# A long-convolution mixer with a six-block MLP: another front, plain fp32 downs for tile A of the first block, and moved low-half splits

## The chip, the cores and the metric

The kernel runs on the 8 cores of one Trainium2 chip, the same program on each, with no exchange between them. The time is in device microseconds, of the slowest core. Each core has TensorE (PE), VectorE (DVE), ScalarE (ACT), GpSimd (POOL), SyncE (SP, which here only issues loads) and 16 DMA engines.

## The reference, cut to what matters

```python
kv  = einsum('bhil,bhjl->bijhl', ctx, ctx)          # pairs of the 8 columns of a head
y   = irfft(rfft(kv, 2L) * rfft(kernel, 2L))[..., :L]  # causal convolution over 512
out = einsum('bijhl,bhil->bjhl', y + kv * D, layernorm(x))
x   = x + tanh(g_xattn) * out
r   = layernorm(x)
for i in range(6):
    r = gelu(r @ W1[i].T + B1[i]) @ W2[i].T + B2[i] + r
    if i < 5: r = layernorm(r) * LN_G[i] + LN_B[i]
return x + tanh(g_ffn) * r
```

x and ctx are (8, 256, 512); W1 is (6, 2048, 512), W2 (6, 512, 2048), all fp32.

## The kernel before

Each core has 256 rows as two tiles of 128, A and B. The work has two parts.

The front makes the mix. The context is turned on TensorE, VectorE and GpSimd multiply its pairs, `conv` multiplies them with shifted taps (`lags`), four heads or halves as 8 units, each with two results in PSUM. `products(unit)` on VectorE multiplies a unit with the turned, normalised x; `add_up(unit)` adds its 8 terms, on VectorE with one tensor_reduce or on GpSimd with three additions by halves (`SUMMED_BY` says who); `fold(unit)` brings the overlap of 11 rows onto 8 into `mixT`. `turn_out(T)` turns the mix back, `add_mix(T)` adds it to x, `norm(0, T)` normalises: statistics on VectorE, `variance_power` on GpSimd, three small operations and xn on VectorE; `turn(0, T)` turns xn for the MLP.

The MLP has 16 `up` steps per block (128 hidden columns each) and 16 `down` steps for each tile. The first K steps (7 in block 0, 3 later) do tiles A and B apart as plain fp32 matmuls on `w1_raw`; the rest do both tiles at once, each product as three fp32r matmuls of high and low halves. A weight pair of two steps is split: ScalarE copies the high half (`split_hi`), VectorE or GpSimd subtracts for the low half (`split_lo`). The hidden values have a high half from a first Gelu and a low half by `hidden_lo`, from a second Gelu that is kept whole. Every `down` is three fp32r matmuls of 128x512 into the tile's bank.

The order of TensorE is the list `steps(L)`. In block 0, A's ups and downs come first (downs four behind), `mix_out` is the turning of B's mix, `turn` that of B's xn, then B's ups, with downs three behind, then the ups of both tiles. VectorE, in the order of `units(L)`, does B's `hidden_lo` and behind each the splits that `FIRST_SPLITS` names; ScalarE does the gelus and `split_hi` in the same order. All queues are served in order.

Weights come through two raw buffers each for w1 and w2, four steps a load (1 MB). SyncE issues them in the written order: after the first four come w2(0,2), w2(0,3), w1(0,2), w1(0,3), w2(1,0) and so on. `load_w2` waits until the low halves of both pairs in its buffer are made; `load_w1` waits for B's ups that read it, or its splits. Before the change the low halves of w2 pairs 0 to 3 of block 0 are made ahead of B's ups, 0 and 1 on GpSimd and 2 and 3 on VectorE. `residual(L, X)` on GpSimd makes the block's residual with bias.

Behind block 0 each block ends with A's statistics under B's last downs, `turn(L+1, A)` two downs before the end, and B's norm under A's first ups.

## Time and profile before

| | us |
|---|---|
| median of 3 runs | 341.99 (341.5 to 343.0) |
| the profiled execution | 341.98 |
| its span, slowest core | 339.0 |
| spans of the eight cores | 336.1 to 339.0 |
| PE busy | 317.0 (94%) |
| DVE, ACT, POOL busy | 237.4, 193.0, 104.8 |

The page gives the busy time of each engine, the span in 40 slices with TensorE's granted clock, and the chain of work that ended last. The timeline lists instructions with start, duration, line and, in brackets, the idle time of the engine ahead of them and who ended it; rows that follow each other on one line are merged (x10). An fp32 matmul has two records, an fp32r matmul and a transpose one.

### The profile page before, as it was taken

What the parts mean: (1) busy time and instruction counts of PE and PEld (TensorE: products, weight loads), DVE (VectorE), ACT (ScalarE), POOL (GpSimd) and SP (SyncE); (2) the same over time, 40 slices, a digit from 0 to 9 for tenths busy, and PEclk for the clock granted to TensorE, in tenths of its full rate; (3) what the DMA queues carried; (4) which work ended last, traced back from release to release, by engine and by line L of the source; (5) the groups of instructions that cost most, each with busy time, mean ns of one, the idle gap of its engine ahead of it and who ended that gap; (6) DMA issues with size and microseconds to landing.
All of it is one profiled execution on the core that took longest, in us unless ns stands there. A gap on an engine that the chain in (4) does not pass through costs nothing.

```text
span 339.0 us, 5455 instructions; the slowest of 8 cores (336.1 to 339.0 us)
## 1 busy us (share of the span) xinstructions
PE 317.0 (94%) x1984; PEld 278.6 (82%) x1984; DVE 237.4 (70%) x389; ACT 193.0 (57%) x380; POOL 104.8 (31%) x119
## 2 busy tenths in 40 slices
PE   5596867999999999999999999999999999998995
PEld 5374667989888899889999889998898998897984
DVE  3669997786467969369974579773599754799411
ACT  3056041687527959059884179781499750797420
POOL 3478473400019300048000084000390000794000
PEclk9599895999999999999999999999999999999999
DMA  7991003477951599703799205998137894065001
GB/s 146 308 261 70 1 0 124 132 228 263 262 204 29 208 276 309 260 7 126 249 296 338 80 10 207 257 326 241 49 126 245 270 313 135 0 219 155 2 0 62
DMA packets 11289, 57.56 MB, mean 170 GB/s; under 512 B 1792, under 2 KB 1792, under 8 KB 5120
## 3 DMA queue, kind: packets, MB, share of 16 engines
q1 hardware_dynamic: 11232, 57.22, 53.3%
q8 instruction: 16, 0.26, 0.3%
q0 software_dynamic: 32, 0.00, 0.3%
q14 instruction: 9, 0.07, 0.1%
HBM read 56.70 MB, written 0.52 MB: 169 GB/s over the span
## 4 chain that ended last, share of the span: by engine, by line
PE 81%; DVE 9%; DMA 4%; issue 2%; POOL 1%; ACT 1%; POOLq 0%; DVEq 0%
PE ps L581 13%; PE ps L583 12%; PE ps L582 12%; PE ps L554 10%; PE ps L566 10%; PE ps L567 9%; PE ps L568 9%; PE ps L508 3%; DMA skip_sb<-skip 3%; DVE summed L898 2%; DMA w_raw<-w 2%; PE ps L532 1%; DVE w_lo L370 1%; DVE prod L883 1%; DVE prod L886 1%
## 5 line engine op out<-in xcount | busy, mean ns | idle before, releaser
L566 PE MATMUL ps<-xT_hi,w_hi 128*128 128x256 f32 x296 | 82.6, 279 | 1.5 <-DVE w_lo L370 1.1
L567 PE MATMUL ps<-xT_lo,w_hi 128*128 128x256 f32 x296 | 82.0, 277 | 0.0
L568 PE MATMUL ps<-xT_hi,w_lo 128*128 128x256 f32 x296 | 82.0, 277 | 0.0
L689 ACT ACTIVATE h_hi<-ps,b 128x256 fp32r<-128x256 f32 (+1 forms) x118 | 51.8, 439 | 51.0 <-PE ps L568 28.4
L566 PEld LDWEIGHTS ps<-xT_hi,w_hi 128*128 128x128 f32 x296 | 55.6, 188 | 6.9 <-issue 3.9
L777 POOL TENSOR_SCALAR var_eps<-mv 128x1 f32<-128x1 f32 x12 | 3.5, 291 | 185.1 <-DVE mv L931 185.1
L370 DVE TENSOR_TENSOR w_lo<-w_raw,w_hi 128x1024 fp32r<-128x1024 f32 x40 | 55.2, 1381 | 6.7 <-ACT w_hi L674 6.0
L567 PEld LDWEIGHTS ps<-xT_lo,w_hi 128*128 128x128 f32 x296 | 55.7, 188 | 2.6
L568 PEld LDWEIGHTS ps<-xT_hi,w_lo 128*128 128x128 f32 x296 | 55.6, 188 | 0.0
L385 DVE TENSOR_TENSOR h_lo<-ps,h_hi 128x256 fp32r<-128x256 f32 (+1 forms) x101 | 37.9, 379 | 22.9 <-ACT ps L690 22.8
L554 PEld LDWEIGHTS ps<-xT_full,w_raw 128*128 128x128 f32 x352 | 43.3, 197 | 3.6 <-issue 1.7
L554 PE MATMUL ps<-xT_full,w_raw 128*128 128x128 f32 x352 | 44.4, 283 | 0.4 <-DVE prod L890 0.4
L674 ACT ACTIVATE w_hi<-w_raw 128x1024 fp32r<-128x1024 f32 x40 | 42.8, 1071 | 2.4 <-DMA w_raw<-w 2.4
L690 ACT ACTIVATE ps<-ps,b 128x256 f32<-128x256 f32 (+1 forms) x101 | 42.8, 423 | 0.0
L581 PE MATMUL ps<-w_hi_a,h_hi 128*128 128x512 f32 x96 | 40.5, 422 | 0.9 <-DVE h_lo L385 0.9
L581 PE MATMUL ps<-w_hi_b,h_hi 128*128 128x512 f32 x96 | 38.2, 398 | 0.0
L582 PE MATMUL ps<-w_lo_a,h_hi 128*128 128x512 f32 x96 | 38.2, 398 | 0.0
L583 PE MATMUL ps<-w_hi_a,h_lo 128*128 128x512 f32 x96 | 38.0, 396 | 0.0
L583 PE MATMUL ps<-w_hi_b,h_lo 128*128 128x512 f32 x96 | 37.8, 393 | 0.0
L582 PE MATMUL ps<-w_lo_b,h_hi 128*128 128x512 f32 x96 | 37.5, 391 | 0.0
L370 DVE TENSOR_TENSOR w_lo_b<-w_raw,w_hi_b 128x1024 fp32r<-128x1024 f32 x24 | 30.4, 1266 | 9.0 <-ACT w_hi_b L674 8.4
L370 DVE TENSOR_TENSOR w_lo_a<-w_raw,w_hi_a 128x1024 fp32r<-128x1024 f32 x22 | 31.4, 1429 | 4.1 <-ACT w_hi_a L674 3.7
(91 smaller groups left out, 463.7 us busy)
## 6 DMA issues: line engine op xcount, KB each, us to landing
w_raw<-w SPq DMA_DIRECT2D x48, 1024.0 KB, 7.7
vec_b<-bias SPq DMA_DIRECT2D x6, 256.0 KB, 11.6
vec_gamma<-gamma SPq DMA_DIRECT2D x5, 256.0 KB, 9.0
vec_beta<-beta SPq DMA_DIRECT2D x5, 256.0 KB, 9.6
lags<-taps SPq DMA_DIRECT2D x4, 256.0 KB, 8.4
ca<-ctx_in SPq DMA_DIRECT2D x2, 256.0 KB, 6.1
y<-x SPq DMA_DIRECT2D x2, 256.0 KB, 8.3
mixed_out<-base SPq DMA_DIRECT2D x2, 256.0 KB, 2.1
```

The costliest lines, as they stand in the source:

```text
L370: eng.tensor_tensor(flat(lo), flat(raw), flat(hi).bitcast(F32), ALU.subtract).then_inc(w_lo_ready[split_engine(item)], 1)
L385: eng.tensor_tensor(h_lo[:, t, c], full, h_hi[:, t, c].bitcast(F32), ALU.subtract).then_inc(h_ready[lo_engine(L, t, who)], 1)
L554: last = pe.matmul(ps[:, bank, 0:P], w1_raw[:, (t // 4) % 2, t % 4, c * P:(c + 1) * P], xT_full[:, c, cols(who)], start=(c == 0), stop=(c ...
L566: pe.matmul(acc_h, hi, xT_hi[:, c, :], start=(c == 0), stop=False)
L567: pe.matmul(acc_h, hi, xT_lo[:, c, :], start=False, stop=False)
L568: last = pe.matmul(acc_h, lo, xT_hi[:, c, :], start=False, stop=(c == LC - 1))
L581: pe.matmul(acc, h_hi[:, t, rows], hi, start=(t == 0), stop=False)
L582: pe.matmul(acc, h_hi[:, t, rows], lo, start=False, stop=False)
L583: pe.matmul(acc, h_lo[:, t, rows], hi, start=False, stop=(t == NH - 1)).then_inc(down_done, 1)
L674: act.activation(flat(hi), flat(raw), ACT.Copy).then_inc(w_hi_ready, 1)
L689: act.activation(h_hi[:, t, c], source, ACT.Gelu, bias=bias)
L690: act.activation(into, source, ACT.Gelu, bias=bias).then_inc(gelu_done, 1)
```

## The change

In the front: the skip vector is loaded from ScalarE's queue, x ahead of the taps; the first norm's small operations move from GpSimd to VectorE; the adds of a unit are a tree of additions on both engines, into two layers of `mixT` whose fold the turning matmuls do (8 fp32 matmuls with the identity in place of 4 transposes); sums 1, 3, 5, 7 are VectorE's; only the gaps of `prod` are zeroed; the PSUM banks of the units change; `turn_out(A)` moves behind unit 6; 18 more small matmuls are run ahead of the conv (9 before, 14 after the turned context, in place of 5 and 3).

In block 0: A's first seven downs are one plain fp32 matmul each, from `h_full` (7 slots) and `w2_raw`, so those units have one Gelu and no low half. A's ups 0 to 6 with downs 0 and 1 come ahead of `mix_out`, downs 2 to 5 behind it, down 6 behind the turning of B. B's downs are four behind. The low halves of w2 pairs 0 to 3 are all VectorE's: pair 0 behind the norm of B, pairs 1, 2 and 3 behind B0, B2 and B3 (`EARLY_LO`); `load_w2` also waits for the plain downs that read its buffer. SyncE's order of weight loads stays.

On GpSimd: residual(0, A) runs ahead of add_up(6); in later blocks the addition to beta and residual(L, A) stand between the power of A and that of B, residual(L, B) behind `hidden_lo`. The norm's three small operations are tensor_scalar.

```diff
-        lag = 4 if L == 0 else 2
-        lag_b = 3 if L == 0 else 2
-        after_turn = 2 if L == 0 else 1
-        for t in range(K):
-            order.append(("up", t, A))
-            if t >= lag:
-                order.append(("down", t - lag, A))
-            if L == 0 and t == MIX_OUT_AT:
-                order.append(("mix_out", 0, B))
-        order += [("down", t, A) for t in range(K - lag, K - after_turn)]
+        lag = 2
+        lag_b = 4 if L == 0 else 2
+        after_turn = 1
+        if L == 0:
+            order += [("up", t, A) for t in range(4)]
+            order += [("down", 0, A), ("up", 4, A), ("up", 5, A), ("down", 1, A), ("up", 6, A), ("mix_out", 0, B)]
+            order += [("down", t, A) for t in range(2, K - after_turn)]
+        else:
+            for t in range(K):
+                order.append(("up", t, A))
+                if t >= lag:
+                    order.append(("down", t - lag, A))
+            order += [("down", t, A) for t in range(K - lag, K - after_turn)]
...
+    SUMMED_BY = ("pool", "dve", "pool", "dve", "pool", "dve", "pool", "dve")
+    Y_BANKS = (0, 2, 6, 0, 4, 2, 0, 4)
...
-    FIRST_SPLITS = {(B, 1): [("w2", 4)], (B, 2): [("w1", 3)], (B, 3): [("w2", 5)], (B, 4): [("w2", 6)],
-                    (B, 5): [("w1", 4)], (B, 6): [("w2", 7)], (BOTH, 7): [("w1", 5)], (BOTH, 9): [("w1", 6)],
-                    (BOTH, 10): [("w1", 7)]}
+    FIRST_SPLITS = {(B, 1): [("w1", 3)], (B, 4): [("w1", 4)], (B, 5): [("w2", 4)], (BOTH, 7): [("w1", 5), ("w2", 5)],
+                    (BOTH, 9): [("w1", 6)], (BOTH, 10): [("w2", 6)], (BOTH, 11): [("w1", 7), ("w2", 7)]}
+    EARLY_LO = {(B, 0): [("w2", 0, 1)], (B, 2): [("w2", 0, 2)], (B, 3): [("w2", 0, 3)]}
...
+    def lo_behind(L, t, who):
+        return (EARLY_LO.get((who, t), []) if L == 0 else []) + splits_behind(L, t, who)
...
+    for item in EARLY_SPLITS[:1] + [s for L in range(NL) for t, who in units(L) for s in lo_behind(L, t, who)]:
+        lo_no[item] = len(lo_no) + 1
+    def plain_down(L, t, X):
+        return L == 0 and X == A and t < plain(0)
...
+        def last_sums(eng, unit, both):
             T, h, (lt0, lt1) = unit // 4, unit // 2 % 2, PIECES[unit % 2]
-            return free_view(mixT, (T * LC + lt0) * P + h * NB * R + first,
-                             [[(lt1 - lt0) * P, 2], [R, NB], [1, count]])
+            into = (T * LC + lt0) * P + h * NB * R
+            for over, first, count in ((0, 0, R), (1, R, SPAN - R)):
+                last = eng.tensor_tensor(free_view(mixT, over * NT * LC * P + into,
+                                                   [[(lt1 - lt0) * P, 2], [R, NB], [1, count]]),
+                                         free_view(both, first, [[NB * SPAN, 2], [SPAN, NB], [1, count]]),
+                                         free_view(both, ROW + first, [[NB * SPAN, 2], [SPAN, NB], [1, count]]), ALU.add)
+            return last
...
+                    if plain_down(pL, 4 * pq, A):
+                        sp.wait_ge(down_done, down_no[pL, min(4 * pq + 3, plain(pL) - 1), A])
...
-            for T in range(NT):
-                sp.dma_start(ca[:, T, :], ctx_in[T]).then_inc(dma_c[T], 16)
-                if T == 0:
-                    load_lags(0)
-                sp.dma_start(y1[:, T, :], x[T]).then_inc(dma_x[T], 16)
-                if T == 0:
-                    load_lags(1)
+            sp.dma_start(ca[:, A, :], ctx_in[A]).then_inc(dma_c[A], 16)
+            sp.dma_start(y1[:, A, :], x[A]).then_inc(dma_x[A], 16)
+            load_lags(0)
+            sp.dma_start(ca[:, B, :], ctx_in[B]).then_inc(dma_c[B], 16)
+            sp.dma_start(y1[:, B, :], x[B]).then_inc(dma_x[B], 16)
+            load_lags(1)
...
-                pe.wait_ge(mix_ready, 4 * (T + 1))
-                pe.wait_ge(mix_copied, 4 * (T + 1))
+                pe.wait_ge(gap_zero, 1)
+                for eng in ("pool", "dve"):
+                    pe.wait_ge(terms_summed[eng], SUMMED_BY[:4 * (T + 1)].count(eng))
                 if T:
                     pe.wait_ge(xT_act, HALF * norm_no(0, A))
                 for c in range(LC):
-                    last = pe.transpose(ps_o[:, c * P:(c + 1) * P], mixT[:, T, c, :], ident[:])
+                    for over in (0, 1):
+                        last = pe.matmul(ps_o[:, c * P:(c + 1) * P], mixT[:, over, T, c, :], ident[:],
+                                         start=(over == 0), stop=(over == 1))
...
+            def down_plain(L, t, X):
+                pe.wait_ge(gelu_done, up_no[L, t, X])
+                pe.wait_ge(dma_w2[(t // 4) % 2], 16 * (2 * L + t // 8 + 1))
+                pe.matmul(ps[:, ACC_BANKS[X], :], h_full[:, full_slot[L, t, X], :], w2_raw[:, (t // 4) % 2, t % 4, :],
+                          start=(t == 0), stop=False).then_inc(down_done, 1)
...
             keep_warm(5)
+            keep_warm(4)
             turn_context(A)
-            keep_warm(3)
+            keep_warm(14)
             conv(A, 0, 0)
-            conv(A, 0, 3)
-            turn_q(A)
+            conv(A, 0, 3, before_last=lambda: turn_q(A))
             turn_context(B)
...
-            turn_out(A)
             conv(B, 1, 0)
             conv(B, 1, 3)
+            turn_out(A)
             conv(B, 1, 1)
-            conv(B, 1, 2, before_last=lambda: turn(0, A))
+            conv(B, 1, 2)
+            turn(0, A)
...
+                if plain_down(L, t, who):
+                    act.activation(into, source, ACT.Gelu, bias=bias).then_inc(gelu_done, 1)
+                    return
...
+            act.dma_start(skip_sb[:], bass.AP(tensor=skip.tensor, offset=0, ap=[[0, P], [1, HEADS]])
+                          ).then_inc(dma_skip, 16)
...
             pool_pairs(B, 0)
             add_up(0)
-            add_up(1)
             pool_pairs(B, 1)
-            split_lo(pool, EARLY_SPLITS[0])
+            add_up(2)
             variance_power(0, A)
             add_up(4)
+            residual(0, A)
             add_up(6)
-            hidden_lo(pool, 0, 0, A)
-            hidden_lo(pool, 0, 1, A)
-            split_lo(pool, EARLY_SPLITS[1])
-            for L in range(NL):
-                K = plain(L)
-                if L:
-                    variance_power(L, B)
-                for t in range(K):
-                    if t >= (1 if L else 2):
-                        hidden_lo(pool, L, t, A)
-                    if L == 0 and t == 2:
-                        variance_power(L, B)
+            variance_power(0, B)
+            residual(0, B)
+            for L in range(1, NL):
+                variance_power(L, A)
+                pool.wait_ge(dma_vec, 16 + 48 * L)
+                link(pool.tensor_tensor(vec_beta, vec_beta, vec_b2[:], ALU.add))
                 residual(L, A)
+                variance_power(L, B)
+                for t in range(1, plain(L)):
+                    hidden_lo(pool, L, t, A)
                 residual(L, B)
-                if L < NL - 1:
-                    variance_power(L + 1, A)
+                if L == NL - 1:
+                    gated(A)
+                    gated(B)
...
+            def first_rstd(T):
+                dve.wait_ge(power1, T + 1)
+                ve, tmp, power, nmr = [ln1[:, T, i:i + 1] for i in range(4)]
+                link(dve.tensor_scalar(tmp, power, ve, power, ALU.mult, ALU.mult))
+                link(dve.tensor_scalar(tmp, tmp, -0.5, 1.5, ALU.mult, ALU.add))
+                link(dve.tensor_scalar(power, power, tmp, None, ALU.mult))
+                dve.tensor_scalar(nmr, mv1[:, T, 0:1], power, -1.0, ALU.mult, ALU.mult).then_inc(rstd1, 1)
...
-                dve.tensor_reduce(free_view(summed, unit * ROW, [[1, ROW]]),
-                                  free_view(prod, (unit % PROD_SLOTS) * BUF, [[1, ROW], [ROW, TERMS]]), AX_X, ALU.add
-                                  ).then_inc(terms_summed["dve"], 1)
-            def fold(unit):
-                dve.wait_ge(terms_summed[SUMMED_BY[unit]], sum_no(unit))
-                over = SPAN - R
-                dve.tensor_tensor(mix_rows(unit, 0, over), sum_rows(unit, 0, over), sum_rows(unit, R, over), ALU.add
-                                  ).then_inc(mix_ready, 1)
-                if unit // 4 == B:
-                    dve.tensor_copy(mix_rows(unit, over, R - over), sum_rows(unit, over, R - over)
-                                    ).then_inc(mix_copied, 1)
+                at, half = (unit % PROD_SLOTS) * BUF, BUF // 2
+                link(dve.tensor_tensor(halves_dve[:], free_view(prod, at, [[1, half]]),
+                                       free_view(prod, at + half, [[1, half]]), ALU.add))
+                link(dve.tensor_tensor(halves_dve[:, 0:half // 2], halves_dve[:, 0:half // 2],
+                                       halves_dve[:, half // 2:], ALU.add))
+                last_sums(dve, unit, vec_both).then_inc(terms_summed["dve"], 1)
...
-                link(dve.scalar_tensor_tensor(out=tmp, in0=var, scalar=EPS, in1=power, op0=ALU.add, op1=ALU.mult))
-                link(dve.tensor_scalar(tmp2, tmp, power, -0.5, ALU.mult, ALU.mult))
-                link(dve.scalar_tensor_tensor(out=rstd, in0=tmp2, scalar=1.5, in1=power, op0=ALU.add, op1=ALU.mult))
+                link(dve.tensor_scalar(tmp, power, var_eps[:], power, ALU.mult, ALU.mult))
+                link(dve.tensor_scalar(tmp2, tmp, -0.5, 1.5, ALU.mult, ALU.add))
+                link(dve.tensor_scalar(rstd, tmp2, power, None, ALU.mult))
...
+            first_rstd(A)
+            add_skip(0)
+            for lt in range(1, LC):
                 near_pairs(dve, A, 0, lt, 0).then_inc(pairs_first, 1)
             first_stats(B)
-            add_skip(1)
-            add_skip(2)
-            add_skip(3)
             for lt in range(LC):
                 near_pairs(dve, A, 1, lt, 1)
             far_pairs(dve, A, 1).then_inc(pairs_first, 1)
-            dve.wait_ge(prod_zero, PROD_SLOTS)
+            first_rstd(B)
+            dve.wait_ge(prod_zero, 2 * PROD_SLOTS)
             dve.wait_ge(qT_ready, 1)
             products(0)
+            add_skip(1)
             products(1)
+            add_skip(2)
+            add_up(1)
+            add_skip(3)
             products(2)
-            add_up(2)
             products(3)
             add_up(3)
-            fold(0)
-            fold(1)
-            fold(2)
-            fold(3)
             dve.wait_ge(qT_ready, 2)
             products(4)
             add_mix(A)
             norm(0, A, lambda: products(5))
+            add_up(5)
             products(6)
-            add_up(5)
             products(7)
-            fold(4)
-            fold(5)
             add_up(7)
-            fold(6)
-            fold(7)
             add_mix(B)
-            norm(0, B, lambda: split_lo(dve, EARLY_SPLITS[2]))
-            split_lo(dve, EARLY_SPLITS[3])
+            norm(0, B)
+            split_lo(dve, EARLY_SPLITS[0])
```

## Rows read from the trace of the kernel before

**Rows 1.** The page: its head and the shares of the chain.
```profile
span 339.0 us, 5455 instructions; the slowest of 8 cores (336.1 to 339.0 us)
...
PE 81%; DVE 9%; DMA 4%; issue 2%; POOL 1%; ACT 1%; POOLq 0%; DVEq 0%
```

**Rows 2.** Timeline of the start: start us, us, engine, line, operation, idle before.
```profile
1.93 0.76 POOL L821 DMA_DIRECT2D skip_sb<-skip  x1
...
13.22 0.69 DVE L858 BATCH_NORM_STATS2 st<-y 128x6 f32<-128x512 f32 x1
...
18.66 0.43 DVE L883 TENSOR_TENSOR prod<-ps,qT 128x256 f32<-128x256 f32 x1 [2.49 <-ACT qT L632]
...
15.19 1.18 POOL L763 TENSOR_SCALAR ln<-ln 128x1 f32<-128x1 f32 x1
```

**Rows 3.** Timeline: sums, folds and norm of the mix, VectorE and GpSimd.
```profile
28.73 2.60 DVE L898 TENSOR_REDUCE summed<-prod 128x176 f32<-128x1408 f32 x1
31.26 1.99 DVE L906 TENSOR_TENSOR mixT<-summed 128x48 f32<-128x48 f32 x1
...
30.83 2.35 POOL L370 TENSOR_TENSOR w_lo_a<-w_raw,w_hi_a 128x1024 fp32r<-128x1024 f32 x1
...
37.60 1.67 POOL L786 TENSOR_TENSOR halves<-prod 128x704 f32<-128x704 f32 x1
...
38.03 1.26 DVE L937 SCALAR_TENSOR_TENSOR ln<-mv,ln 128x1 f32<-128x1 f32 x1
...
40.33 0.86 DVE L940 TENSOR_SCALAR xn<-y,mv,ln 128x512 f32<-128x512 f32 x1
```

**Rows 4.** Timeline of TensorE: conv, turn of mix, ups of B, up 8.
```profile
17.93 5.08 PE L508 MATMUL ps<-pairs,lags 128*128 128x288 f32 x20
...
52.81 1.08 PE L520 MATMUL ps<-ident,mixT 128*128 128x128 f32 x4 [4.41 <-DVE mixT L906]
...
61.97 3.73 PE L554 MATMUL ps<-xT_full,w_raw 128*128 128x128 f32 x32
...
72.37 0.40 PE L581 MATMUL ps<-w_hi_a,h_hi 128*128 128x512 f32 x1
...
74.01 0.36 PE L566 MATMUL ps<-xT_hi,w_hi 128*128 128x256 f32 x1 [0.78 <-DVE w_lo L370]
```

**Rows 5.** Windows around the turned mix: busy time, then PEclk, DMA share.
```profile
52.00:56.00 4.00, 3.19 (x14) 3.12 (x15) 2.71 (x9) 0.36 (x2) 0.28 (x1) 0.50 0.54 223
```

**Rows 6.** Timeline of SyncE: first issue of two w2 loads, two w1 loads.
```profile
49.32 11.21 SPq L410 DMA_DIRECT2D w_raw<-w  x2
65.73 5.09 SPq L402 DMA_DIRECT2D w_raw<-w  x2
```

**Rows 7.** DMA issues: a lone load, then two together (last: us to landing).
```profile
w_raw<-w SPq DMA_DIRECT2D x1, 1024.0 KB, 5.8
...
w_raw<-w SPq DMA_DIRECT2D x1, 1024.0 KB, 7.7
...
w_raw<-w SPq DMA_DIRECT2D x1, 1024.0 KB, 10.4
```

**Rows 8.** Timeline of B: pattern of VectorE, split of w1 pair 4.
```profile
68.16 0.28 DVE L385 TENSOR_TENSOR h_lo<-ps,h_hi 128x128 fp32r<-128x128 f32 x1
68.48 1.23 DVE L370 TENSOR_TENSOR w_lo_b<-w_raw,w_hi_b 128x1024 fp32r<-128x1024 f32 x1
...
72.64 1.23 DVE L370 TENSOR_TENSOR w_lo<-w_raw,w_hi 128x1024 fp32r<-128x1024 f32 x1 [1.27 <-ACT w_hi L674]
...
71.54 1.06 ACT L674 ACTIVATE w_hi<-w_raw 128x1024 fp32r<-128x1024 f32 x1 [1.14 <-DMA w_raw<-w]
```

**Rows 9.** Timeline at the first layer boundary.
```profile
96.90 0.55 DVE L940 TENSOR_SCALAR xn<-base,mv,ln 128x512 f32<-128x512 f32 x1
...
97.56 0.60 PE L532 MATMUL ps<-ident,xn 128*128 128x128 f32 x4
...
103.67 1.28 POOL L803 TENSOR_TENSOR vec_beta<-vec_beta,vec_b 128x512 f32<-128x512 f32 x1
```

More of the change, by code:

```diff
@@ L169, in in_sbuf @@
     def in_sbuf(L, t, who):
-        return lo_engine(L, t, who) == "pool"
+        return plain_down(L, t, who) or lo_engine(L, t, who) == "pool"
+    full_slot, full_before, full_users = {}, {}, []
+    for L, t, who in unit_list:
+        if in_sbuf(L, t, who):
+            full_slot[L, t, who] = len(full_users) % H_SLOTS
+            full_before[L, t, who] = full_users[-H_SLOTS] if len(full_users) >= H_SLOTS else None
+            full_users.append((L, t, who))
     def h_bank(n):
@@ L258, in mixer_mlp_kernel, with y_before @@
         ps = ctx.enter_context(nc.psum_tensor("ps", [P, 8, 512], F32))
-        Y_BANK, C_BANK, Q_BANK, O_BANK, S_BANK = 0, 4, 5, 6, 7
+        C_BANK, Q_BANK, O_BANK, S_BANK = 4, 5, 6, 7
         ps_o, ps_s = ps[:, O_BANK, :], ps[:, S_BANK, :]
-        T_BANK, T_BANK_DVE, ACC_BANKS = O_BANK, C_BANK, (S_BANK, Y_BANK)
-        def y_bank(unit):
-            return {4 * NT - 2: C_BANK, 4 * NT - 1: Y_BANK}.get(unit, Y_BANK + 2 * (unit % 2))
+        T_BANK, T_BANK_DVE, ACC_BANKS = O_BANK, C_BANK, (S_BANK, 0)
+        def y_before(unit):
+            return next((m for m in range(unit - 1, -1, -1) if Y_BANKS[m] == Y_BANKS[unit]), None)
         def bank_view(bank, offset, dims):
@@ L381, in hidden_lo @@
             if in_sbuf(L, t, who):
[L382 removed]
+                full = h_full[:, full_slot[L, t, who], :]
             else:
@@ L684, in gelu @@
                 if in_sbuf(L, t, who):
-                    k = h_no[L, t, who]
-                    if k > H_SLOTS:
-                        act.wait_ge(h_ready["pool"], k - H_SLOTS)
-                    into = h_full[:, (k - 1) % H_SLOTS, :]
+                    into = h_full[:, full_slot[L, t, who], :]
+                    old = full_before[L, t, who]
+                    if old and plain_down(*old):
+                        act.wait_ge(down_done, down_no[old])
+                    elif old:
+                        act.wait_ge(h_ready["pool"], h_no[old])
+                if plain_down(L, t, who):
+                    act.activation(into, source, ACT.Gelu, bias=bias).then_inc(gelu_done, 1)
+                    return
                 act.activation(h_hi[:, t, c], source, ACT.Gelu, bias=bias)
@@ L727, in _ @@
                 split_hi(item)
-            for unit in range(4):
-                act.wait_ge(terms_summed[SUMMED_BY[unit]], sum_no(unit))
-                over = SPAN - R
-                act.activation(mix_rows(unit, over, R - over), sum_rows(unit, over, R - over), ACT.Copy
-                               ).then_inc(mix_copied, 1)
             act.wait_ge(dma_const, 48)
```

110 lines of the change are left out of this document (47 added, 63 removed).

## The prediction, made before the run

> **What bounds the kernel now.** I read the page's head and its chain first, then the timeline of the first 62 us engine by engine, then the weight loads, then one layer boundary. The span is 339.0 us on the slowest core, the spread over the cores is 3 us, and the chain is 81% TensorE [rows 1]. So from the moment when TensorE gets the first rows of tile B (61.97 us, call it U) to the end, the time is TensorE's own: 277.0 us. Ahead of U it is not: it is a start that waits for small loads, then a stretch in which VectorE is never free, then a norm of B. The change works almost only ahead of U, so the question is how much earlier U comes, and whether the 277 us stay 277 us. The profiled execution took 341.98 us with this span, which is 2.98 us around it, and it is the median of the runs shown (341.99).
>
> **The start.** Conv waits for the skip vector, which GpSimd's queue issued at 1.93 us and which landed 9.4 us later; products(0) starts at 18.66 us [rows 2]. The change issues it from ScalarE's queue at about 2.2 us. No row shows that queue; the bounds are 9.4 us and the 2.6 us of the first context load, and either is off the path, since now add_skip(0) stands behind first_rstd(A). What ends late instead is VectorE's first_rstd(B), ahead of products(0): x of B is now the fifth load and not the sixth, so stats(B) may start at about 12.4 us and not 13.22; 0.9 us of statistics, 1.35 us of pair products, the eps and power on GpSimd (about 1.0 us, of which the first is held up by those products, as one of the old small operations was for 1.18 us) and four small VectorE operations, about 0.25 us each, give 16.5 us for products(0), 2.2 us earlier. The keep-warm matmuls (9+14, two records each) reach to about 9.9 us, so that conv runs at the full clock; this is cover, since VectorE comes later anyway.
>
> **The tree adds.** A tensor_reduce takes 2.60 us [rows 3]. In its place stand additions over 704, 352, 128 and 48 columns; from VectorE's additions in this trace (1.23 us for 1024, 0.29 us for 128) they are 0.92+0.56+0.21+0.12 = 1.8 us, and the folds and copies go. But the fold at 31.26 us took 1.99 us for 48 columns, until GpSimd's 2.35 us subtraction had ended, and a 0.16 us operation of the norm took 1.26 us beside GpSimd's 1.67 us addition [rows 3], while the reduces took 2.60 us each time, whatever GpSimd did. So the reduce didn't wait for GpSimd and the new additions do. I let them take turns, one instruction each: a sum of VectorE beside one of GpSimd (3.4 us) ends both after some 5 us. The three small operations of the norm become tensor_scalar, for which no row beside a busy GpSimd is free of doubt; see below.
>
> **From products(0) to U.** Ten conv records take 2.47 us at the full clock, a slice of `up` (two records of 128 columns) 0.218 us [rows 4]. TensorE's order now puts units 2 to 6 and then turn_out(A) in a row: 16.5 + products(0) and add_skip(1) 1.75 + 5 x 2.47 + turn_q 0.45 = 31.0 us. GpSimd's sums 0 and 2, its pairs and VectorE's sums 1 and 3 in turns end at about 32.0 us. turn_out is now 8 fp32 matmuls, 16 records of 0.112 us: 1.8 us in place of 4 transposes, 0.45 us; it ends at 33.9 us, against 34.7. Then add_mix and statistics 1.9 us, power 0.9, three small operations and xn 1.4, 0.5 us of waiting for GpSimd's add_up(4): xn of A at 38.7 us (before: 41.2). Turn and copy 1.4 us: ups of A at 40.1. Seven ups and two plain downs are one unbroken 9 x 0.87 = 7.8 us: 47.9 us; sums 5, 7, 4, 6 with residual(A) among them end at about 49.2 us (before: 52.7). mix_out 1.9 us, add_mix to xn(B) 4.2 us with nobody on GpSimd in the way, turn and copy 1.5 us: 56.8 us. TensorE idles for some 3 us before the turn of A, and in this trace such waits brought half clock (0.50 in the stretch after the wait for mix_out) [rows 5]; 0.5 us for that. U = 57.3 us, a gain of 4.7 us; bounds 54.0 us (TensorE's queue alone, no turn-taking) and 59 us (every addition waits a whole one of GpSimd).
>
> **The plain downs.** A fp32 slice of 128 columns costs 0.218 us, so 512 columns cost 0.87 us; three fp32r matmuls of 512 columns cost 0.70 us [rows 4]. Each of the seven is 0.17 us dearer: 1.2 us. Five of them lie under waits (for the norm of B, or its copy); the two in the run of ups cost 0.35 us, hidden by the sums that end 1.3 us later. I count nothing.
>
> **What the plain downs move: the weight loads.** This decides the case. SyncE's queue holds, in order, w2(0,2), w2(0,3), w1(0,2), w1(0,3), and the change leaves that order. w2(0,2) was issued at 49.32, w2(0,3) at 60.5, before U, and w1(0,2) at 65.73 us = U+3.8, as soon as up B3 was done [rows 6]. It landed after 5.8 us [rows 7], ScalarE split it at 71.54, VectorE at 72.64, and up 8 started at 74.01 = U+12.04 [rows 4, 8], 0.8 us late already. Now w2(0,2) waits for the low half of w2 pair 1 and w2(0,3) for that of pair 3, and these have moved from ahead of U to behind B0, B2 and B3 on VectorE. Hidden_lo and a split are 1.46 us together there [rows 8]: B0 can start at U+1.8, and with pair 1, w1 pair 3, pair 2 and pair 3 that is four times 1.46: w2(0,3) is issued at U+7.65 and w1(0,2), queued behind it although up B3 was done long ago, at U+8.1, and as the second of two. Alone it would land at +5.8 us, U+13.9; of two loads issued 0.4 us apart the first took 7.7 and the second 10.4 us, the latter with a third behind [rows 7], so at most U+18.5. Here w2(0,2) is in flight too: I take 9.0, U+17.1, nearer to the second. The way from landing to up 8 was 2.47 us: up 8 at U+19.6. TensorE gets there at 7 x 0.87 + 3 x 0.70 + 1.38 + 0.70 = U+10.3. The wait is 9.3 us, and against U+12.04 the price is 7.5 us (4.3 to 8.9). Queued behind the wait are gelu B5 and B6 on ScalarE and hidden_lo B5, B6 and 7 on VectorE; TensorE needs them only after up 9. After so long a wait the clock is at half [rows 5]: each us at half costs 0.5, a return in 2 to 7 us costs 1.0 to 3.4, I take 2.0.
>
> **The layer boundaries.** Before, GpSimd did nothing between the power of A and that of B. Now it adds b2 to beta at once (1.28 us), while VectorE makes xn; TensorE turns xn 0.1 us after it is done (96.90+0.55 to 97.56) [rows 9], so a delay of xn is a delay of TensorE. The same operation took 0.86 us beside GpSimd [rows 3]: 0.3 us, plus 0.1 for the small ones, five times: 2.0 us (0 to 3.3 if only xn waits). residual(A) ends ahead of stats(B) and hidden_lo isn't later than before; the old residuals lay under B's ups, off the path. The last layer's gated residuals are done 20 us before the end: nothing.
>
> **The sum.** 339.0 - 4.7 + 7.5 + 2.0 + 2.0 = 345.8 us of span, and 2.98 around it: 348.8 us.
>
> **The rivals.** (1) Faster: the front's gain outlasts the late load. If turn-taking is rare, U = 54.5 (-7.5); if w1(0,2) lands like a lone load, +4.3; clock +1.0, boundaries 0: 336.8 + 3.0 = 339.8. It decides when w1(0,2) lands before about U+14. For it: 5.6 to 5.8 us for every lone load; against it: it is not alone. If the queue doesn't hold it at all, U -4.7 and the old U+12 with 2.0 at the boundaries give 339.3. Together 0.15. (2) In between, within 0.5%: 0.12. (3) As forecast, 345 to 352: 0.58. (4) Every tensor_scalar of the norm waits until GpSimd's addition has ended: xn ends at 97.5 + 0.75 + 0.62 = 98.9 in place of 97.45, some 1.4 us a boundary, 7 in all in place of 2: 353.8 us, 0.15. For it is the fold that waited for a whole subtraction, against it the 0.86 us row [rows 3].
> The Trainium skill ("SBUF — State Buffer", Who interferes with whom) has tensor_scalar among the operations that can take both port pairs and says that the one issued second "fully blocks"; by that case 4 would hold, in part at least, and it says that tensor_reduce never contends on this chip, with which the reduce rows agree.
> (5) The sums of the front cost what they save (U = 61): -1.0 + 7.5 + 2.0 + 2.0 gives 352.5; it is within the upper end, and its chance is in (3) and (4).
>
> **How the numbers follow.** A measurement tells 0.5%, 1.7 us, from no change. Under 340.3: 0.15; 340.3 to 343.7: 0.12; above: 0.73. The range of 8 in 10 leaves out the fast half of (1) and the end of (4): 340.5 to 354.0.
>
> **What would show it.** In the profile after: products(0) near 16.5 us; the first fp32 `up` of B near 57.3; w1(0,2) issued right behind w2(0,3), 8 us after that; a hole of 6 to 10 us in TensorE's row ahead of up 8 with the split of w1 as its releaser, and PEclk 5 behind it; xn rows of 0.8 us or more at each boundary and a turn that waits for them. The prediction is wrong if that hole is under 4 us, or U under 54.

## The result, and the profile after

The changed kernel takes 348.81 us (346.94 to 358.13), the kernel before 341.99 us: ratio 1.0176, 95% interval 1.0143 to 1.0209. One of its executions (358.13) had a die at a lower clock and counts in no comparison: without it the median is 348.1, and the change costs 6.0 us. The profiled execution took 348.81 us with a span of 347.0.

The experiments ran on several chips, on which the kernel before took 341.7 to 342.6 us. A difference between two of them is therefore taken from their ratios to the kernel before, where 0.001 is 0.34 us.

The page of the changed kernel: its head, TensorE's granted clock in 40 slices, the costliest matmul with the idle time ahead of it, the chain.

```profile
span 347.0 us, 5538 instructions; the slowest of 8 cores (338.1 to 347.0 us)
...
PEclk9899789976999999999999999999999999999999
...
PE 81%; DVE 9%; DMA 5%; POOL 2%; issue 1%; ACT 1%; SPq 0%; ACTq 0%
...
L589 PE MATMUL ps<-xT_hi,w_hi 128*128 128x256 f32 x296 | 83.0, 280 | 9.9 <-DVE w_lo L389 9.9
```

Against [rows 1] the span is 8.0 us longer and the spread over the cores 8.9 us in place of 2.9. The clock has dips in the second slice (the first conv), in the fifth and sixth (A's ups) and in the ninth and tenth (up 8), and one group of matmuls has 9.9 us of idle time ahead of it.

The timeline of the slowest core (3) from the turn of A's xn to up 8, TensorE; U is the `up` at 58.49.

```profile
38.52 0.66 PE L555 MATMUL ps<-ident,xn 128*128 128x128 f32 x4 [2.24 <-DVE xn L970]
40.04 6.71 PE L577 MATMUL ps<-xT_full,w_raw 128*128 128x128 f32 x32 [0.86 <-ACT xT_full L736]
...
50.98 1.95 PE L542 MATMUL ps<-ident,mixT 128*128 128x128 f32 x16
52.77 3.60 PE L598 MATMUL ps<-w_raw,h_full 128*128 128x512 f32 x8
57.00 0.65 PE L555 MATMUL ps<-ident,xn 128*128 128x128 f32 x4 [0.63 <-DVE xn L970]
...
58.49 4.70 PE L577 MATMUL ps<-xT_full,w_raw 128*128 128x128 f32 x40
...
79.04 0.55 PE L589 MATMUL ps<-xT_hi,w_hi 128*128 128x256 f32 x1 [9.90 <-DVE w_lo L389]
```

The same stretch on SyncE, ScalarE and VectorE: the issue of w2(0,2) and w2(0,3), of w1(0,2) and w1(0,3), then the two halves of the first split of w1(0,2).

```profile
61.80 4.65 SPq L431 DMA_DIRECT2D w_raw<-w  x2
66.50 0.89 SPq L421 DMA_DIRECT2D w_raw<-w  x2
...
76.58 1.06 ACT L708 ACTIVATE w_hi<-w_raw 128x1024 fp32r<-128x1024 f32 x1 [12.75 <-DMA w_raw<-w]
...
77.67 1.23 DVE L389 TENSOR_TENSOR w_lo<-w_raw,w_hi 128x1024 fp32r<-128x1024 f32 x1 [11.41 <-ACT w_hi L708]
```

w1(0,2) is issued at 66.50 = U+8.0 and not U+3.8 [rows 6]; it is split 10.1 us later, where it took 5.8 [rows 7]. Up 8 starts at U+20.55, where it was U+12.04 [rows 4].

Windows around it: the busy time of PE, PEld, DVE, ACT, POOL, then PEclk, DMA share, GB/s.

```profile
72.00:76.00 4.00, 0.00 (x0) 0.00 (x0) 0.00 (x0) 0.00 (x0) 0.00 (x0) 0.68 1.00 418
76.00:80.00 4.00, 0.96 (x4) 0.99 (x5) 2.29 (x3) 3.42 (x8) 0.00 (x0) 0.50 0.14 55
80.00:84.00 4.00, 4.00 (x19) 3.71 (x18) 3.56 (x6) 2.95 (x5) 0.00 (x0) 0.54 0.02 4
84.00:88.00 4.00, 4.00 (x31) 3.74 (x30) 1.72 (x4) 2.83 (x6) 0.00 (x0) 1.00 0.55 184
```

So the 8.0 us divide into three: U came 3.48 us earlier (61.97 to 58.49), up 8 started 8.51 us later behind U, and from up 8 to the end it took 268.0 us and not 265.0. All engines but the DMA ones stand still from 69.1 to 76.6 us; then TensorE has 5 us of work at half clock, which costs 2.3 us (0.96 x 0.50 + 4.00 x 0.46).

The cores differ far more than before. U on the eight cores is 52.4 to 58.9 us, median 54.5; it was 59.8 to 62.1, median 60.9. On the median core the front gained 6.4 us, on the slowest only 3.5. The hole ahead of up 8 is 7.2 to 10.3 us on all eight.

### The profile page after: what moved, and what is told of

It is laid out like the page before. It is cut to its first block, busy times and chain, and to the rows that moved or that the text cites. A ratio compares the mean times of both kernels' runs of the same rounds, so it can differ in the third digit from the quotient of the medians.

```text
span 347.0 us, 5538 instructions; the slowest of 8 cores (338.1 to 347.0 us)
## 1 busy us (share of the span) xinstructions
PE 324.5 (94%) x2031; PEld 283.8 (82%) x2031; DVE 230.2 (66%) x401; ACT 190.5 (55%) x369; POOL 84.8 (24%) x107
## 4 chain that ended last, share of the span: by engine, by line
PE 81%; DVE 9%; DMA 5%; POOL 2%; issue 1%; ACT 1%; SPq 0%; ACTq 0%
PE ps L577 11%; PE ps L614 10%; PE ps L616 10%; PE ps L615 10%; PE ps L589 10%; PE ps L590 10%; PE ps L591 10%; PE ps L528 5%; DMA w_raw<-w 3%; PE ps L555 2%; DMA y<-x 2%; DVE xn L970 2%; DVE st L960 1%; PE ps L542 1%; DVE base L956 1%
## 5 line engine op out<-in xcount | busy, mean ns | idle before, releaser
L728 ACT ACTIVATE h_hi<-ps,b 128x256 fp32r<-128x256 f32 (+1 forms) x111 | 49.3, 444 | 37.7 <-PE ps L591 26.9
L589 PEld LDWEIGHTS ps<-xT_hi,w_hi 128*128 128x128 f32 x296 | 56.3, 190 | 13.7 <-issue 10.6
L389 DVE TENSOR_TENSOR w_lo<-w_raw,w_hi 128x1024 fp32r<-128x1024 f32 x40 | 49.0, 1225 | 20.8 <-ACT w_hi L708 19.6
L807 POOL TENSOR_SCALAR var_eps<-mv 128x1 f32<-128x1 f32 x12 | 2.6, 217 | 201.2 <-DVE mv L961 201.2
L577 PEld LDWEIGHTS ps<-xT_full,w_raw 128*128 128x128 f32 x352 | 44.4, 203 | 5.2 <-issue 4.6
L577 PE MATMUL ps<-xT_full,w_raw 128*128 128x128 f32 x352 | 45.6, 289 | 0.9 <-ACT xT_full L736 0.9
L614 PE MATMUL ps<-w_hi_a,h_hi 128*128 128x512 f32 x89 | 37.1, 417 | 0.0
L615 PE MATMUL ps<-w_lo_a,h_hi 128*128 128x512 f32 x89 | 35.4, 398 | 0.0
L616 PE MATMUL ps<-w_hi_a,h_lo 128*128 128x512 f32 x89 | 35.2, 396 | 0.0
L389 DVE TENSOR_TENSOR w_lo_b<-w_raw,w_hi_b 128x1024 fp32r<-128x1024 f32 x24 | 29.3, 1220 | 8.2 <-ACT w_hi_b L708 7.7
L741 ACT ACTIVATE xT_full<-ps,b_cols,g_cols 128x128 f32<-128x128 f32 x20 | 8.1, 456 | 47.1 <-PE ps L555 47.1
```

The lines of the kernel that those rows point to most:

```text
L389: eng.tensor_tensor(flat(lo), flat(raw), flat(hi).bitcast(F32), ALU.subtract).then_inc(w_lo_ready, 1)
L577: last = pe.matmul(ps[:, bank, 0:P], w1_raw[:, (t // 4) % 2, t % 4, c * P:(c + 1) * P], xT_full[:, c, cols(who)], start=(c == 0), stop=(c ...
L589: pe.matmul(acc_h, hi, xT_hi[:, c, :], start=(c == 0), stop=False)
L614: pe.matmul(acc, h_hi[:, t, rows], hi, start=(t == 0), stop=False)
L615: pe.matmul(acc, h_hi[:, t, rows], lo, start=False, stop=False)
L616: pe.matmul(acc, h_lo[:, t, rows], hi, start=False, stop=(t == NH - 1)).then_inc(down_done, 1)
```

## The experiments

U is taken on each core as the first fp32 `up` of B, the hole is the idle time ahead of up 8.

**1. The load of w1 out of the queue's way.** The changed kernel with one line moved:

```diff
                 load_w2(L, 2)
+                load_w1(L, 2)
                 if L == 0:
                     load_w2(L, 3)
-                load_w1(L, 2)
```

> The changed kernel with one load moved: SyncE issues w1(0,2) ahead of w2(0,3), behind w2(0,2). Queue theory (the w1 load stands behind a w2 load that waits for a late split): w1(0,2) is issued some 4 us behind the first up of B, lands 6 to 7 us later, TensorE's hole of 9.9 us ahead of up 8 shrinks to under 2 us, the half clock behind it (2.4 us) goes, and the time falls by 9 to 12 us, to 337 to 340 us, under the kernel before. Rival (the hole is paid elsewhere: the next split, of w2 pairs 6 and 7 or w1 pair 5, is late instead, or the loads share the bandwidth): the hole moves behind up 8 and the time falls by under 4 us, to 345 us or more.

Measured 342.95 us, ratio 1.0009 (0.9977 to 1.0041): 5.7 us less than the changed kernel, most of its loss, but short of what was expected, 337 to 340. On the slowest core the load is issued at U+3.8, as before the change, but is second to w2(0,2), issued 0.5 us ahead of it, and takes 10.3 us: the hole is 6.3 us (2.5 to 6.8 over the cores).

```profile
71.67 0.55 PE L589 MATMUL ps<-xT_hi,w_hi 128*128 128x256 f32 x1 [6.25 <-DVE w_lo L389]
```

The place in the order costs 4.2 us of issue, and the other load in flight 4.5 us of landing (10.3 for 5.8).

**2. The late load in the kernel before.** The reverse: only the cause is put in, with w2(0,3) held back and w1 queued behind it.

```diff
+                if (L, q) == (0, 3):
+                    sp.wait_ge(up_done, up_no[0, 6, B])
```

> The kernel before with one wait more: w2(0,3) is held until the last of B's seven plain ups is done, so that w1(0,2), queued behind it, is issued some 8.5 us behind B's first up and not 3.8. Nothing else differs. Queue theory: a hole of 8 to 10 us ahead of up 8, half clock behind it, 350 to 354 us, though front, downs and boundaries are those of before. Rival (the load is late but ScalarE or VectorE would have been late there anyway): under 345 us.

Measured 354.76 us, ratio 1.0365 (1.0324 to 1.0407): the whole loss, and more, from this one wait. TensorE's timeline on core 2, the second slowest, shows the same row as the changed kernel's:

```profile
84.95 0.55 PE L568 MATMUL ps<-xT_hi,w_hi 128*128 128x256 f32 x1 [10.74 <-DVE w_lo L370]
```

Up 8 is at U+22.0 there (U+18.2 to U+22.0 over the cores, the hole 7.0 to 10.7), w1(0,2) issued at U+9.0. The kernel before had no slack for this load.

**3. The hole filled with work.** The changed kernel with 40 fp32 matmuls of 128 columns, whose result nobody reads, ahead of up 8; the load is as late as before.

```diff
+                if (L, t) == (0, 8):
+                    for _ in range(40):
+                        pe.matmul(ps[:, T_BANK, 0:P], ident[:], ident[:], start=True, stop=True)
```

> The changed kernel with 40 small fp32 matmuls into an idle bank put ahead of up 8, so that TensorE computes through 8.9 us of its hole; results are unchanged. Clock theory: up 8 starts at the same time, but at the full clock; PEclk stays 9, and 2.0 to 2.5 us go: about 346.4 us. Rival (the half clock costs nothing, since ScalarE's and VectorE's backlog behind the hole sets the pace): same as the changed kernel within 0.7 us.

Measured 345.91 us, ratio 1.0111 (1.0076 to 1.0146): 2.2 us below the changed kernel. The windows of its slowest core show full clock where the changed kernel had 0.50 and 0.54:

```profile
76.00:80.00 4.00, 3.47 (x27) 3.15 (x26) 3.32 (x6) 4.00 (x10) 0.00 (x0) 1.00 0.20 82
80.00:84.00 4.00, 4.00 (x31) 3.74 (x30) 3.68 (x5) 3.89 (x8) 0.00 (x0) 1.00 0.21 33
```

Up 8 starts at U+20.1, no earlier, and yet the time falls: an idle TensorE costs its length and the half clock behind it. By the profile this is 1.5 us (266.5 from up 8 to the end, for 268.0), by the rows above 2.3, by the ratios 2.2.

**4. GpSimd's order at the layer boundaries put back.** The changed kernel, with the addition to beta and the residual of A behind `hidden_lo`, as they stood.

```diff
                 variance_power(L, A)
-                pool.wait_ge(dma_vec, 16 + 48 * L)
-                link(pool.tensor_tensor(vec_beta, vec_beta, vec_b2[:], ALU.add))
-                residual(L, A)
                 variance_power(L, B)
                 for t in range(1, plain(L)):
                     hidden_lo(pool, L, t, A)
+                pool.wait_ge(dma_vec, 16 + 48 * L)
+                link(pool.tensor_tensor(vec_beta, vec_beta, vec_b2[:], ALU.add))
+                residual(L, A)
                 residual(L, B)
```

> The changed kernel with GpSimd's order at the layer boundaries as before the change (power of A, power of B, hidden_lo, then the addition to beta and both residuals). My prediction had the new order cost 2.0 us, 0.4 at each boundary: 346.8 us. By the trace of the changed kernel, where a layer takes 47.16 us and took 47.0: 0.5 to 1.0 us, 348 us. Rival (the new order helps, since the old residuals collide with the low halves of B): slower than the changed kernel by 0.5 us or more.

Measured 349.4 us, ratio 1.021 (1.0169 to 1.0252), 1.2 us more than the changed kernel, though the intervals overlap. With the old order VectorE's operations are slowed by the residuals that run beside them, and TensorE waits at each boundary; timeline of core 0, VectorE then TensorE:

```profile
109.68 3.33 DVE L982 TENSOR_TENSOR xT_lo<-xT_full,xT_hi 128x512 fp32r<-128x512 f32 x2
...
113.35 0.47 PE L614 MATMUL ps<-w_hi_a,h_hi 128*128 128x512 f32 x1 [0.74 <-DVE h_lo L404]
```

That wait of 0.73 to 0.75 us stands at all five boundaries of every core. A block takes 47.9 us there for 47.16, and the last block 51.3 to 51.4 for 49.9, on all eight cores. From up 8 to the end the median core takes 271.2 us for 268.4. The times show only 1.2 of these 2.8 us, in part because up 8 came earlier on the slowest core (77.95 for 79.04). So the new order isn't a cost of 2 us; what it loses at xn it wins behind it. One thing stays open: in the kernel before, the same old order stands with blocks of 47.0 us and without that wait, so the wait hangs on another part of the change too, which no run separates.

**5. w1 ahead of both w2 loads.** SyncE's order is w1(0,2), w2(0,2), w2(0,3), w1(0,3).

```diff
+                if L == 0:
+                    load_w1(L, 2)
                 load_w2(L, 2)
                 if L == 0:
                     load_w2(L, 3)
-                load_w1(L, 2)
+                else:
+                    load_w1(L, 2)
```

> The changed kernel with its loads in the order w1(0,2), w2(0,2), w2(0,3), w1(0,3). Theory (order of the queue): the load now waits for nothing but the last plain up that reads its buffer (unit 3 of B), so it is issued 2 us behind U (8.0 in the changed kernel, 3.8 with w2(0,2) ahead of it) and alone. With 7.7 to 9 us to land, 1.1 and 1.2 to split, up 8 starts at about U+13, against U+16.9 with w2(0,2) ahead; the hole is 2 to 3.5 us, the half clock behind it shorter. 340.5 (339.5 to 341.5). Rival (what is left over the kernel before is not the load): no less than the 342.9 of the order w2(0,2), w1(0,2).

Measured 341.31 us, ratio 0.9962 (0.9934 to 0.9989). The issue stays at U+3.8 and not the 2 us that I wrote: unit 3 of B is done only then (32 matmuls in 3.7 us). What is gained over experiment 1 comes from standing first: up 8 starts at U+11.0 to U+13.7, the hole is 0.35 to 3.1 us. The slowest core has the longest:

```profile
70.69 0.36 PE L592 MATMUL ps<-xT_hi,w_hi 128*128 128x256 f32 x1 [3.10 <-DVE w_lo L389]
```

The loss of the change is gone, and what is left of the front's gain shows for the first time.

**6. A's turn kept warm.** Experiment 5 with 13 small matmuls around the turn of A.

```diff
+            keep_warm(10)
             turn(0, A)
+            keep_warm(3)
```

> The same with 10 dummy 128-column fp32 matmuls (0.22 each) ahead of the turn of A and 3 between the turn and the ups of A, so that TensorE is busy while VectorE makes xn (2.2 us) and ScalarE the copies (0.9). Theory (the half clock in A's ups, x32 5.4 to 6.7 us on seven cores where one at full clock has 3.8, is what puts U later): the x32 are 3.8 us on all cores, U 1.6 to 2.8 earlier on these, 338.5 (337.5 to 339.5), that is 1.5 to 2.5 below the run without them. Rival (sums of B and not TensorE set U): U unmoved, 340.5.

Measured 339.45 us, ratio 0.992 (0.9891 to 0.995): 1.4 us less than experiment 5, just under what the clock theory said, and the intervals overlap. What the traces show of the cause is plain. The 32 matmuls of A's ups, 5.2 to 6.7 us in experiment 5, are 3.81 us on all eight cores. The row of the slowest:

```profile
40.44 3.81 PE L580 MATMUL ps<-xT_full,w_raw 128*128 128x128 f32 x32 [0.20 <-ACT xT_full L741]
```

**7. The tree taken back to a reduce.** Experiment 5, with VectorE's first two additions of each sum made by one tensor_reduce.

```diff
-                link(dve.tensor_tensor(halves_dve[:], free_view(prod, at, [[1, half]]), ...
-                link(dve.tensor_tensor(halves_dve[:, 0:half // 2], halves_dve[:, 0:half // 2], ...
+                link(dve.tensor_reduce(free_view(vec_both, 0, [[1, 2 * ROW]]),
+                                       free_view(prod, at, [[1, 2 * ROW], [2 * ROW, TERMS // 2]]), AX_X, ALU.add))
```

> The same as the order w1(0,2) first, with VectorE's sums of units 1, 3, 5, 7 made by one tensor_reduce to two rows (1408 elements in, about 2.6 us) in place of the first two adds of the tree (0.88 to 1.62 and 0.69 to 1.14), the last two adds kept. Theory (VectorE waits for TensorE in this phase, 4.9 us idle ahead of the mix of B): each of the sums grows by 0.5 at most, units 1 and 3 stand ahead of A's mix, so +0.5 to +1.0 us: 341.2 (340.3 to 342.2). Rival (tree adds and GpSimd hold each other up, so the tree saves nothing): 340.5 or less, with GpSimd's own adds shorter (0.94 for 352 elements in place of 1.46 to 1.67).

Measured 342.35 us, ratio 0.9998 (0.9968 to 1.0028), against 0.9962 (0.9934 to 0.9989): the intervals touch, so the 1.2 us is likely but not certain. The timelines say how little the tree is worth, and why. First the changed kernel: sum 1 on VectorE, GpSimd's addition of 352 columns beside it, sum 5 and its neighbour.

```profile
22.11 0.88 DVE L936 TENSOR_TENSOR vec_both<-prod 128x704 f32<-128x704 f32 x1
23.02 1.14 DVE L938 TENSOR_TENSOR vec_both<-vec_both 128x352 f32<-128x352 f32 x1
24.19 0.69 DVE L372 TENSOR_TENSOR mixT<-vec_both 128x128 f32<-128x128 f32 x2
...
38.38 1.62 DVE L936 TENSOR_TENSOR vec_both<-prod 128x704 f32<-128x704 f32 x1
...
22.11 1.67 POOL L818 TENSOR_TENSOR halves<-halves 128x352 f32<-128x352 f32 x1
...
36.51 1.67 POOL L816 TENSOR_TENSOR halves<-prod 128x704 f32<-128x704 f32 x1
```

Then with the reduce:

```profile
28.83 2.65 DVE L939 TENSOR_REDUCE vec_both<-prod 128x352 f32<-128x1408 f32 x1
...
29.19 0.93 POOL L821 TENSOR_TENSOR halves<-halves 128x352 f32<-128x352 f32 x1
```

Beside a tree GpSimd's addition of 352 columns takes 1.46 to 1.67 us in three sums of four; in the fourth it takes 1.00, and VectorE's of 704 columns is the one that is stretched (the row of 1.62 above, for 0.88). Beside the reduce it takes 0.93 to 1.00. VectorE's whole sums take 2.8, 3.1, 3.9 and 2.9 us as trees, 3.8, 3.1, 3.2 and 3.1 with the reduce: 0.5 us less in all.

**8. The rest of the hole filled.** Experiment 6 with 14 such matmuls (3 us) ahead of up 8, as in experiment 3.

```diff
+                if (L, t) == (0, 8):
+                    for _ in range(14):
+                        pe.matmul(ps[:, T_BANK, 0:P], ident[:], ident[:], start=True, stop=True)
```

> The kernel with the dummies ahead of and behind the turn of A, and 14 more (3 us at full clock) ahead of up 8 of the first block. Theory (an idle TensorE of 2 to 4 us ahead of up 8 costs its own length and then half clock for 3 to 4 us): the hole's length stays, the half clock behind it goes, 1 to 1.5 us below the run without them: 337.3 (336.5 to 338.5), which beats the kernel before by 1.2%. Rival (with a hole of 3 us the clock does not fall at all): no gain, or a loss of up to 0.5 where the dummies outlast the load: 338.5 to 339.

Measured 339.6 us, ratio 0.9932 (0.9907 to 0.9957): no gain over experiment 6. The rival's number holds, but its reason, that the clock doesn't fall, does not: in experiment 6 the granted clock was 0.5 for some 3 us behind the holes of 2.2 to 3.0 us, on four of the eight cores, the slowest among them, and the windows of the filled run show full clock there. Why that gave nothing is not settled; at the first boundary, at 98 to 102 us, three cores of the filled run have such a stretch of half clock, and two of experiment 6.

**9. The vectors of block 1 far ahead.** At the first boundary the first split down of A waits for GpSimd's h_lo: 0.8 to 1.75 us on six cores of the changed kernel, up to 2.9 in experiments 5 and 6, where everything comes earlier. GpSimd waits for the bias of block 1 ahead of it, a wait that the change put there. Experiment 6 with those three loads issued behind w1(0,3):

```diff
                 if L:
                     load_w2(L, 3)
+                else:
+                    load_vectors(1)
```

> The kernel with w1(0,2) first and the dummies ahead of the turn of A, and the three loads of the next block's vectors (gamma, beta, bias) issued right behind w1(0,3) in place of behind four weight loads. Theory (new wait at the first boundary: GpSimd waits for the bias, lands 3.5 to 3.7 us late, and queued behind that wait and the residual of A are the h_lo of A's units, for which TensorE waits 0.8 to 2.4 us ahead of its first split down): GpSimd's wait goes, the hole of TensorE ahead of that down falls under 0.3 us, 338.2 (337.3 to 339.0), 1.2 below the run without. Rival (it only hides another wait, the weights of the next block, which now land later): the same 339.4, with a wait for weights in the first ups of the next block.

Measured 342.72 us, ratio 0.9991 (0.9963 to 1.0018): 2.4 us more than experiment 6, the rival. GpSimd's wait is gone, but on the slowest core the vectors took 13 to 17 us to land and the weights beside them 10.3. The profiled execution (344.66 us) is the longest of its runs; in it five of the eight cores have a wait of TensorE of 1.75 to 4.1 us between 80 and 91 us, for which experiment 6 has at most 0.5. On the slowest ScalarE waits for w2 and TensorE behind it:

```profile
87.47 1.06 ACT L716 ACTIVATE w_hi_a<-w_raw 128x1024 fp32r<-128x1024 f32 x1 [3.30 <-DMA w_raw<-w]
...
90.27 0.77 PE L620 MATMUL ps<-w_hi_b,h_hi 128*128 128x512 f32 x1 [3.20 <-DVE h_lo L404]
```

**10. A's turn kept warm, alone.** The changed kernel with the diff of experiment 6 and nothing else.

> The changed kernel with only the dummies (10 ahead of the turn of A, 3 between it and A's ups); queue order as changed. Theory (half clock in A's ups sets U): A's 32 matmuls take 3.8 us on all cores in place of 5.3 to 6.7, U 1.6 to 2.8 us earlier; the load's hole moves with U, since the load is issued 8 us behind U, and stays 7 to 10 us: 346.5 (345.5 to 347.3). Rival (an earlier U only makes the hole longer, since the time at which the load lands is set by the HBM and not by U): 348.8, hole 10 to 12 us.

Measured 346.46 us, ratio 1.0124 (1.0104 to 1.0144), 1.8 us below the changed kernel. A's 32 matmuls are 3.81 us on every core, U is 51.8 to 54.4 us, and the hole keeps its 7.3 to 11.0 us: it moves with U, since the load is issued 8.0 us behind U on each core.

**11. The vectors a little ahead.** Experiment 6 with the vectors behind w1(1,0), about 11 us later than in experiment 9.

```diff
                     load_w1(L + 1, 0)
+                    if L == 0:
+                        load_vectors(1)
                     load_w1(L + 1, 1)
                     load_w2(L + 1, 1)
-                    load_vectors(L + 1)
+                    if L:
+                        load_vectors(L + 1)
```

> The kernel with w1(0,2) first and the dummies ahead of the turn of A, and the vectors of block 1 issued behind w1(1,0): some 8 us earlier than there (they no longer stand behind the 6 to 8 us that SyncE waits for w1(1,1)'s buffer), and some 11 us later than right behind w1(0,3), where they took 13 to 17 us to land beside two weight loads that ScalarE then waited 3.3 us for. Theory (the bias's late landing costs 0.8 to 2.4 us at the first boundary): GpSimd's wait for the bias falls under 1 us, TensorE's wait for h_lo of A there goes, 338.3 (337.4 to 339.1). Rival (three more transfers beside w2(1,0) and w1(1,0) put off those, as they did further ahead): 339.4 or more, with ScalarE or TensorE waiting for weights of block 1 between 85 and 105 us.

Measured 337.49 us (337.03 to 338.43), ratio 0.9898 (0.986 to 0.9936). Against experiment 6 that is 0.8 us less by the ratios and 2.0 by the times, and the intervals overlap. The traces show what went: from block 1's first `up` to block 2's seven cores of experiment 6 take 48.0 to 50.9 us, and all eight take 47.2 here. No wait of 0.35 us or more is left at any boundary on any core; GpSimd goes on to the bias without a pause:

```profile
92.59 0.57 POOL L816 TENSOR_TENSOR ln<-var_eps,half_power 128x1 f32<-128x1 f32 x1
93.12 1.29 POOL L877 TENSOR_TENSOR vec_both<-vec_both,vec_b 128x512 f32<-128x512 f32 x1
```

This beats both kernels, the changed one by 9.5 us.

A caution on experiments 8, 10 and 11: in the profiled execution of the changed kernel and in those of experiments 1, 3, 4, 5, 6, 7 and 9, products(0) starts at 16.3 us or later on one or two cores; in those of 8, 10 and 11 on none. A part of what these three show may be that.

## Why the prediction came out as it did

The forecast was 348.8 us, the profiled execution took 348.81, and the median is 348.1. That agreement is partly luck: terms were off by about 1 us each, two up and two down, and cancelled. On the slowest core, against the sum 339.0 - 4.7 + 7.5 + 2.0 + 2.0 = 345.8, the trace has 339.0 - 3.5 + 8.5 + 3.0 = 347.0, and 1.8 us around the span in place of 2.98.

**The mechanism was right.** "w1(0,2), queued behind it although up B3 was done long ago": issued at U+8.0 (forecast U+8.1), on all cores. The hole was put at 9.3 us and is 9.9. Experiment 2 makes the loss by this cause alone in the kernel before, experiments 1 and 5 take it away in the changed one.

**The landing, 9.0 us, was undersized**: 10.1 here, the 1.0 us by which 7.5 became 8.5; the way from landing to up 8, 2.47 us, is 2.46. Experiments 1 and 5 show that it is the transfers beside it that matter: second to w2(0,2) it took 10.3, first it was split in time for a hole of 0.35 to 3.1 us.

**U, 57.3 us, was the most mis-sized term, and for the wrong reason.** I counted 0.5 us for the half clock in A's ups; the 32 matmuls took 6.71 us for 3.81, a loss of 2.9, and experiment 10 gives back 1.8 us by keeping TensorE busy. "Sums 5, 7, 4, 6 ... end at about 49.2" was nearly right (48.1), but VectorE wasn't the late one there: it waited 4.9 us for TensorE's mix_out, which ended at 52.9. I had TensorE at 47.9 ready and waiting; without the half clock it would have been level with the sums.

**products(0) at 16.5 us** was set, I wrote, by first_rstd(B). On six cores it started at 13.2 to 14.8 us, and on the two slowest at 17.1 and 17.6; on core 3 it was released by qT. There x of A landed late (VectorE's statistics at 8.3 and 8.8 us, for 5.9 to 7.4 on the others), TensorE idled 2.6 and 3.0 us ahead of the conv, and the conv ran at half clock. The timeline of core 3:

```profile
8.27 0.69 DVE L886 BATCH_NORM_STATS2 st<-y 128x6 f32<-128x512 f32 x1 [6.29 <-DMA y<-x]
...
11.74 3.90 PE L528 MATMUL ps<-pairs,lags 128*128 128x288 f32 x8 [2.58 <-DVE lags L905]
...
16.11 0.87 ACT L666 ACTIVATE qT<-ps 128x512 f32<-128x512 f32 x2 [3.83 <-PE ps L500]
...
17.08 0.43 DVE L920 TENSOR_TENSOR prod<-ps,qT 128x256 f32<-128x256 f32 x1 [1.36 <-ACT qT L666]
```

Those eight conv records are 2.1 to 2.2 us on the cores where the wait was 1.4 us or less. "The keep-warm matmuls reach to about 9.9 us, so that conv runs at the full clock" was wrong by 1.8 us on the slowest cores. My test "U under 54" is met on four of the eight cores, where U came 6.6 to 9.0 us earlier than on the same core before; the time of the slowest core doesn't show them.

**The tree adds.** "I let them take turns": the rows of experiment 7 show that additions on both engines lengthen one another and that a reduce doesn't lengthen GpSimd's; they overlap and don't alternate. The estimate of 1.8 us for a sum was far off (2.8 to 3.9), the 5 us for a pair of sums too high (some 3 to 4.5). Neither set U on the slowest core, where VectorE waited for TensorE.

**The clock behind the hole, 2.0 us**, was 2.3 by the windows and 2.2 by experiment 3.

**The boundaries, 2.0 us**, failed by the step "0.3 us, plus 0.1 for the small ones, five times". From block to block it takes 47.2 us for 47.0, some 0.15 at each of four. The timeline of the changed kernel, GpSimd and VectorE at the first boundary, then at the second:

```profile
104.95 1.27 POOL L869 TENSOR_TENSOR vec_both<-vec_both,vec_b 128x512 f32<-128x512 f32 x1 [0.85 <-DMA vec_b<-bias]
...
104.88 1.63 DVE L970 TENSOR_SCALAR xn<-base,mv,ln 128x512 f32<-128x512 f32 x1
...
152.11 1.30 POOL L869 TENSOR_TENSOR vec_both<-vec_both,vec_b 128x512 f32<-128x512 f32 x1
...
152.93 0.76 DVE L970 TENSOR_SCALAR xn<-base,mv,ln 128x512 f32<-128x512 f32 x1
```

xn ends 0.29 us after the addition's end at the first (106.51 for 106.22) and 0.28 at the second (153.69 for 153.41), so it does wait for the addition, as rival 4 had it. On the other seven cores the first boundary's addition starts 0.6 to 2.4 us behind xn, as the bias landed late, and xn takes 0.55 us as in [rows 9]. What rival 4 had wrong is the price: at the second boundary the three small operations ran beside the addition in 0.15 to 0.27 us each, so the addition, which starts 0.8 us ahead of xn, is nearly over when xn comes. It costs 0.2 us, and 1.1 once, at the first boundary of this one core, and not 1.4 each time. That xn is held off at the second boundary, where the addition starts 0.8 us ahead, agrees with the Trainium skill ("SBUF — State Buffer", Who interferes with whom), by which the one issued second blocks; the small ones, of one element a partition, weren't held. At the first boundary xn's record starts 0.07 us ahead of the addition's and xn is held all the same, so that row doesn't bear the order out.

From up 8 to block 1's first `up` it takes 29.4 us for 25.4 (2.3 of clock, 1.1 of xn, the rest not settled), over the four next blocks 0.6 more.

Against it stands a gain I had counted at nothing: from the last block's first `up` to the end it takes 49.9 us and took 51.6. In the kernel before, the residuals ran beside the last block's splits; four of VectorE's subtractions of 1.2 us took 1.4 to 2.3 between 301 and 310 us, TensorE waited 0.93 and 0.36 us behind them, and TensorE's busy time in the 36 us from 300 us on was 34.25; it is 36.00 now. "The old residuals lay under B's ups, off the path" is the step that failed. Experiment 4, which puts them back there, has the last block at 51.3 to 51.4 us again, on every core.

**The plain downs.** Eight records take 3.60 us, four downs at 0.86 to 0.90 us for 0.87 expected. Four of them fill the time in which B is normalised, as forecast.

## What to carry to other kernels

When work moves behind a point, look through every queue that waits for it: a load that needs nothing from the moved work is late all the same if it stands behind one that does. Put the load with the nearest due time first and alone, and give transfers with slack a place between bursts, neither at the end of the queue nor beside an urgent one. Count a long idle stretch of TensorE as its length plus the half clock behind it: in these runs the clock fell behind every hole of 3.5 us or more ahead of up 8, and behind most of those of 2.2 to 3.1 us. Read U or its like on every core, since the slowest one decides.
